# Stacks of q and k made in half batches of 8 heads, the later ones inside the self-attention

## What was changed

The six groups of a stack are put in another order, so that the three parts of q of one group run follow each other. Columns of the weights of q and k are sorted on VectorE once, so that a projection of 128 rows holds 8 heads with the heads innermost; in DRAM a row of a stack is then one run of 8 heads x 512 tokens, 8 KB. A half batch of 8 heads (two units) is projected, split, stored and stacked at a time, with 3 loads for q and 6 for k. Half batches 0 to 3 are projected ahead of the attention; 4 to 7, and v of batches 2 and 3, are projected in units 1 to 8, in the four PSUM banks that the row maxima use, and the k stack holds four half batches in turn. The parts of a half batch are split by ScalarE (twice), VectorE and GpSimd. The maxima of units 0 and 1 come after the projections. The loops over batches are unrolled.

```diff
-Q_PART = (0, 0, 1, 1, 0, 2)
-K_PART = (0, 1, 0, 1, 2, 0)
+Q_PART = (0, 1, 2, 0, 1, 0)
+K_PART = (0, 0, 0, 1, 1, 2)
+Q_RUNS = ((0, 3), (3, 2), (5, 1))
+STACK_LOADS = len(Q_RUNS) + len(K_PART)
...
+KBUF = 4
...
+Q_IN = {1: 4, 3: 5, 5: 6, 7: 7}
+K_IN = {2: 4, 4: 5, 6: 6, 8: 7}
+V_IN = {3: (2, 0), 4: (2, 1), 5: (3, 0), 6: (3, 1)}
+QK_AT, V_AT, TURN_AT = 3, 11, 7
...
-    kst = sb("kst", NB * H * S, BF16, R_K, MROWS)
+    kst = sb("kst", KBUF * HB * S, BF16, R_K, MROWS)
...
-    scr = [nc.dram_tensor(f"scr{n}", [NB, D, 3, S], BF16).ap() for n in "qk"]
+    scr = [nc.dram_tensor(f"scr{n}", [NHB, 3, P, S], BF16).ap() for n in "qk"]
...
+        def store_parts(hb):
+            for qk in range(2):
+                sp.wait_ge(s_p3[hb % 2], hb // 2 * 2 + qk + 1)
+                sp.dma_start(scr[qk][hb].rearrange("r p t -> p r t"),
+                             parts[hb % 2][qk][:, :].rearrange("p (r t) -> p r t", r=3)).then_inc(s_st[hb % 2][qk], 16)
+
+        def load_stacks(hb):
+
+            if hb >= KBUF:
...
+                sp.wait_ge(s_exp, HG * QT * 2 * (hb - KBUF + 1))
...
+            at = hb * HB * S
+            sp.wait_ge(s_st[hb % 2][0], 16 * (hb // 2 + 1))
+            for g, n in Q_RUNS:
+                sp.dma_start(qst[HD * g:HD * (g + n), at:at + HB * S],
+                             scr[0][hb, 0:n].rearrange("r (d h) t -> (r d) (h t)", d=HD)).then_inc(s_stack[hb % 2], 16)
+            at = hb % KBUF * HB * S
+            sp.wait_ge(s_st[hb % 2][1], 16 * (hb // 2 + 1))
+            for g, r in enumerate(K_PART):
+                sp.dma_start(kst[HD * g:HD * (g + 1), at:at + HB * S],
+                             scr[1][hb, r].rearrange("(d h) t -> d (h t)", d=HD)).then_inc(s_stack[hb % 2], 16)
...
+        store_parts(0)
+        load_stacks(0)
+        store_parts(1)
+        load_stacks(1)
+        load_x(2)
+        load_x(3)
+        store_parts(2)
...
-        def make_stacks(b):
-            for qk in range(2):
-                sp.wait_ge(s_p3, 2 * b + qk + 1)
-                sp.dma_start(scr[qk][ds(b, 1)].rearrange("b (m p) r t -> p (b m) (r t)", p=P),
-                             parts[qk][:, :].rearrange("p (m a) -> p m a", m=KD)).then_inc(s_st[qk], 16)
-            sp.wait_ge(s_stack, 192 * b)
-            for qk, stack, part in ((0, qst, Q_PART), (1, kst, K_PART)):
-                sp.wait_ge(s_st[qk], 16 * (b + 1))
-                for g, r in enumerate(part):
-                    sp.dma_start(stack[HD * g:HD * g + HD, ds(b * H * S, H * S)].rearrange("d (h t) -> d h t", h=H),
-                                 scr[qk][ds(b, 1), :, r].rearrange("b (h d) t -> d (b h) t", d=HD)).then_inc(s_stack, 16)
...
-        for b in range(NB - 1):
-            make_stacks(b)
-        max_rows(0, 0)
-        make_stacks(NB - 1)
-        with sp.Fori(0, NB - 1) as b:
-            for j in range(NU):
-                max_rows(NU * b + j + 1, j + 1)
+        max_rows(0)
+        load_stacks(2)
+        max_rows(1)
+        store_parts(3)
+        max_rows(2)
+        load_stacks(3)
+        for w in range(3, NUN - 3):
+            max_rows(w)
+            if 4 <= w < 12 and w % 2 == 0:
+                store_parts(2 + w // 2)
+            if 4 <= w < 12 and w % 2 == 1:
+                load_stacks(2 + w // 2)
...
+        def part1(hb, qk):
+            act.wait_ge(s_mready, ready("qk"[qk], hb))
+            if hb >= 2:
+                act.wait_ge(s_st[hb % 2][qk], 16 * (hb // 2))
+            act.activation(parts[hb % 2][qk][:, 0:S], ps[:, ring_bank("qk"[qk], hb), :], ACT.Copy,
+                           scale=SCALE if qk == 0 else 1.0).then_inc(s_p1, 1)
+
+        def part2(hb, qk):
+            act.wait_ge(s_mfree, ready("qk"[qk], hb))
+            act.activation(parts[hb % 2][qk][:, S:2 * S], tmp[hb % 2][qk][:, :], ACT.Copy).then_inc(s_p2, 1)
...
+                if u in Q_IN and n == 6:
+                    part1(Q_IN[u], 0)
+                if u in Q_IN and n == 9:
+                    part2(Q_IN[u], 0)
...
+        def rest_of_part1(hb, qk):
+            dve.wait_ge(s_p1, 2 * hb + qk + 1)
+            if hb >= 2:
+                dve.wait_ge(s_p3[hb % 2], hb // 2 * 2)
             dve.scalar_tensor_tensor(
-                out=tmp[qk][:, :].rearrange("p (m t) -> p m t", m=KD), in0=ps[:, at:at + 2, :],
-                scalar=SCALE if qk == 0 else 1.0,
-                in1=parts[qk][:, :].rearrange("p (m r t) -> p m r t", m=KD, r=3)[:, :, 0, :],
-                op0=ALU.mult, op1=ALU.subtract).then_inc(s_r1, 1)
-
-        def row_max(w, k, j):
-            if k == 0 and not (isinstance(w, int) and w < 2):
+                out=tmp[hb % 2][qk][:, :], in0=ps[:, ring_bank("qk"[qk], hb), :],
+                scalar=SCALE if qk == 0 else 1.0, in1=parts[hb % 2][qk][:, 0:S],
+                op0=ALU.mult, op1=ALU.subtract).then_inc(s_mfree, 1)
+
+        def v_out(b, i):
+            dve.wait_ge(s_mready, ready("v", b, i))
+            dve.tensor_copy(vall[:, (b * QT + 2 * i) * D:(b * QT + 2 * i + 2) * D],
+                            ps[:, ring_bank("v", b, i), :]).then_inc(s_mfree, 1)
...
+        def unit_maxima(w):
+            for k in range(MT):
+                row_max(w, k)
+                if k == QK_AT and w - 2 in Q_IN:
+                    rest_of_part1(Q_IN[w - 2], 0)
+                if k == QK_AT and w - 2 in K_IN:
+                    rest_of_part1(K_IN[w - 2], 1)
+                if k == V_AT and w - 2 in V_IN:
+                    v_out(*V_IN[w - 2])
+                if k == TURN_AT and w > 0:
+                    max_T(w - 1)
+
+        for qk, (w_s, w_p) in enumerate(((wq_s, wq_p), (wk_s, wk_p))):
+            dve.wait_ge(s_w[qk], 16)
+            dve.tensor_copy(w_p[:, :].rearrange("p (a d h) -> p a d h", d=HD, h=HB),
+                            w_s[:, :].rearrange("p (a h d) -> p a d h", d=HD, h=HB)).then_inc(s_turn, 1)
...
+            ring_free("qk"[qk], hb)
+            for k in range(KD):
+                mm = pe.matmul(ps[:, ring_bank("qk"[qk], hb), :],
+                               (wq_p, wk_p)[qk][:, k * D + m * P:k * D + (m + 1) * P],
+                               xTb[b][:, k * S:(k + 1) * S], start=(k == 0), stop=(k == KD - 1))
+            mm.then_inc(s_mready, 1)
+
+        def project_v(b, i):
+
+            if (b, i) == (0, 0):
+                pe.wait_ge(s_w[2], 16)
+            ring_free("v", b, i)
+            for half in range(2):
                 for k in range(KD):
-                    if which < 2:
-                        mm = pe.matmul(ps[:, at + i, :], (wq_s, wk_s)[which][:, k * D + i * P:k * D + (i + 1) * P],
-                                       xTb[b][:, k * S:(k + 1) * S], start=(k == 0), stop=(k == KD - 1))
-                    else:
-                        mm = pe.matmul(ps[:, at + i // 2, (i % 2) * D:(i % 2 + 1) * D],
-                                       xTb[b][:, k * S + i * P:k * S + (i + 1) * P],
-                                       wv_s[:, k * D:(k + 1) * D], start=(k == 0), stop=(k == KD - 1))
-                if i == (KD if which < 2 else QT) - 1:
-                    mm.then_inc(s_proj, 1)
-                between()
-
-        for b in range(NB):
-            w, at = b - 2, [0]
-
-            def between():
-
-                for _ in range((0, 2, 3)[which] if w == 0 else 2 if w == 1 else 0):
-                    if at[0] == 0 and w == 0:
-                        pe.wait_ge(s_ident, 3)
-                        pe.wait_ge(s_stack, 192)
-                    if at[0] == 8 and w == 1:
-                        max_turn(0, 0)
-                    if at[0] < MT:
-                        max_half(w, at[0], w)
-                        at[0] += 1
-            for which in range(3):
-                project(b, which, between)
+                    t = k * S + (2 * i + half) * P
+                    mm = pe.matmul(ps[:, ring_bank("v", b, i), half * D:(half + 1) * D], xTb[b][:, t:t + P],
+                                   wv_s[:, k * D:(k + 1) * D], start=(k == 0), stop=(k == KD - 1))
+            mm.then_inc(s_mready, 1)
+
+        for hb in range(4):
+            if hb >= 2:
+                for i in range(2):
+                    project_v(hb - 2, i)
+            for qk in range(2):
+                project(hb, qk)
+        pe.wait_ge(s_ident, 3)
...
+            max_half(w, k)
+            if k == QK_AT and w - 2 in Q_IN:
+                project(Q_IN[w - 2], 0)
+            if k == QK_AT and w - 2 in K_IN:
+                project(K_IN[w - 2], 1)
+            if k == V_AT and w - 2 in V_IN:
+                project_v(*V_IN[w - 2])
...
-        with pe.Fori(0, NB - 1) as b:
-            for j in range(NU):
-                unit(NU * b + j, b, j, False)
-        for j in range(NU):
-            unit(NU * (NB - 1) + j, NB - 1, j, True)
+        for u in range(NUN):
+            unit(u)
```

More of the change, by code:

```diff
@@ L49, with ring_order @@
 NO_TOKEN = 2 * T
+HB = H // 2
+NHB = 2 * NB
+NUN = NB * NU
+KBUF = 4
+MT = HG * (S // P)
+Q_IN = {1: 4, 3: 5, 5: 6, 7: 7}
```

(264 more changed lines are left out.)

93 lines of the change are left out of this document (33 added, 60 removed).

## The computation

```python
def _L0_attn_ref(x, w_q, w_k, w_v, w_o):        # x: 4 x 512 x 256
    q = x @ w_q.T; k = x @ w_k.T; v = x @ w_v.T
    q, k, v = (a.reshape(B, S, 16, 16) for a in (q, k, v))
    scores = jnp.einsum('bqhd,bkhd->bhqk', q, k) * 16 ** (-0.5)
    weights = jax.nn.softmax(scores, axis=-1)
    out = jnp.einsum('bhqk,bkhd->bqhd', weights, v)
    return out.reshape(B, S, 256) @ w_o.T
x = _layernorm(x + _L0_attn_ref(x, ...))
```

## Baseline

| | before |
|---|---|
| time, median of 3 runs | 889.71 us (887.09 to 896.5) |
| profiled execution, its own time | 889.74 us |
| its span | 888.0 us |
| TensorE busy, share of the span | 686.3 us, 77% |
| VectorE busy | 349.9 us, 39% |
| ScalarE busy | 285.8 us, 32% |
| DMA packets | 75777, 103.61 MB |
| packets under 2 KB | 60637 |
| granted TensorE clock, mean of the span | 0.888 |

### Profiler output for the unedited kernel

One profiled execution on the slowest core, in us unless ns is written; L12 is line 12 of the kernel. 1 busy time (PEld: TensorE's weight loads), 2 busy tenths in 40 slices (PEclk: granted clock), 3 DMA queues, 4 the chain that ended last, 5 costly groups with the idle time before them and its releaser, 6 DMA issues.

```text
span 888.0 us, 13256 instructions
## 1 busy us (share of the span) xinstructions
PE 686.3 (77%) x4099; PEld 449.1 (51%) x4100; DVE 349.9 (39%) x750; ACT 285.8 (32%) x501; POOL 212.3 (24%) x265
## 2 busy tenths in 40 slices
PE   7572266999999986764677862099999999999980
PEld 3230111322222245541213652089999999999970
DVE  2252344888888546653443875000000000000004
ACT  3220133767666643332354211011111111111112
POOL 1020100111111122112111067213333333333322
PEclk9876786999999999886689995599999999999995
DMA  6999992000001430858713722356666566656615
GB/s 207 129 170 169 141 151 32 3 1 1 1 1 44 136 53 37 134 82 130 98 53 101 250 77 50 105 161 180 175 169 177 167 173 180 174 174 175 170 45 189
DMA packets 75777, 103.61 MB, mean 117 GB/s; under 512 B 15044, under 2 KB 60637, under 8 KB 75742
## 3 DMA queue, kind: packets, MB, share of 16 engines
q1 hardware_dynamic: 63006, 90.53, 45.0%
q0 software_dynamic: 8512, 8.44, 5.8%
q10 hardware_dynamic: 4224, 4.19, 1.7%
HBM read 82.95 MB, written 21.40 MB: 118 GB/s over the span
## 4 chain that ended last, share of the span: by engine, by line
PE 64%; DMA 14%; DVE 7%; SPq 5%; POOL 4%; issue 3%; ACT 2%; DVEq 0%; ACTq 0%; POOLq 0%
PE ps L1566 16%; PE ps L1577 15%; PE ps L1288 7%; DMA scrq<-parts 7%; PE ps L1297 7%; PE ps L1233 5%; SPq L393 3%; POOL metas L664 3%; DMA qst<-mT 3%; PE ps L1381 2%; PE ps L1454 2%; PE ps L1447 2%; DMA qst<-scr_q 1%; PE ps L1413 1%; DVE xr L993 1%
## 5 line engine op out<-in xcount | busy, mean ns | idle before, releaser
L890 DVE TENSOR_REDUCE nmx<-ps 128x1 f32<-128x512 f32 x256 | 160.4, 681 | 55.0 <-PE ps L1233 55.0
L745 ACT ACTIVATE probs<-ps 128x512 f32<-128x512 f32 x256 | 133.8, 606 | 93.7 <-PE ps L1288 93.6
L1566 PEld LDWEIGHTS ps<-xtT,w1c 128*128 128x128 f32 x1248 | 147.1, 194 | 4.3 <-issue 2.4
L1566 PE MATMUL ps<-xtT,w1c 128*128 128x128 f32 x1248 | 147.6, 277 | 1.8 <-ACT xtT L845 1.8
L1577 PE MATMUL ps<-wexp,hidT 128*128 x624 | 141.0, 379 | 0.0
L1198 DVE TENSOR_SCALAR yw<-ps,mt 128x256 f32<-128x256 f32 x39 | 18.9, 484 | 292.2 <-PE ps L1577 292.2
L1577 PEld LDWEIGHTS ps<-wexp,hidT 128*128 128x128 f32 x624 | 115.6, 190 | 14.2
L1288 PE MATMUL ps<-qst,kst 99*128 (+1 forms) x256 | 96.4, 396 | 33.9 <-DMA qst<-mT 31.8
L1233 PE MATMUL ps<-kst,qst 96*128 (+1 forms) x256 | 94.6, 396 | 33.6 <-DVE nmx L890 17.3
L851 ACT ACTIVATE hidT<-ps 128x1024 f32<-128x1024 f32 x39 | 40.0, 1024 | 229.8 <-PE ps L1566 229.8
L703 POOL DMA_INDIRECT acc<-yw,mt x39 | 61.7, 1582 | 172.0 <-DVE yw L1198 172.0
(11 more groups left out here) (162 smaller groups left out, 668.1 us busy)
## 6 DMA issues: line engine op xcount, KB each, us to landing
w1c<-in_w1T SPq DMA_DIRECT2D x39, 1024.0 KB
wexp<-in_w2T SPq DMA_DIRECT2D x8, 1024.0 KB, 5.5
qst<-scrq SPq DMA_DIRECT2D x24, 256.0 KB, 9.2
kst<-scrk SPq DMA_DIRECT2D x24, 256.0 KB, 19.7
qst<-scr_q SPq DMA_DIRECT2D x24, 256.0 KB, 8.8
scrq<-parts SPq DMA_DIRECT2D x4, 768.0 KB, 18.1
scrk<-parts SPq DMA_DIRECT2D x4, 768.0 KB, 18.6
scr_q<-parts SPq DMA_DIRECT2D x4, 768.0 KB, 3.4
```

What stands on the lines that cost most here:

```text
L745: act.activation(probs[n % 8][:, :], ps[:, 4 + n % 3, :], ACT.Exp).then_inc(s_exp, 1)
L890: dve.tensor_reduce(nmx[j % 2][:, k:k + 1], ps[:, slot, :], AX.X, ALU.max, negate=True).then_inc(s_mfree, 1)
L1566: mm = pe.matmul(ps[:, 2 * (j % 2) + f // 4, f % 4 * P:(f % 4 + 1) * P], w1c[j % 2][:, k * FF + f * P:k * FF + (f + 1) * P], xtT[j % 2][:, ...
```

## Measured

The edit saved 6.2% of the run time.

The changed kernel took 837.14 us (median of 4 runs, 832.12 to 841.58) beside 892.16 us for the kernel before on the same chip: ratio 0.9384, 95% interval 0.9303 to 0.9464. The profiled execution has a span of 829.9 us where the one before had 888.0.

A forecast was written before the change was run, and what follows sets the result against it. The prediction took DMA to bound the kernel ahead of the attention and TensorE from there. 889.7 - 81 (earlier start) + 18 (moved matmuls) + 6 (VectorE and held banks) = 833 us, range 816 to 855.

The forecast's parts named there:

- Bounded by DMA ahead of the attention: Kernel before, 50 to 80 us: DMA queues full (share 1.12) at 155 GB/s, TensorE busy only 17.7 of 30 us.
- The first scores for exponentials start only at 141.06 us: Kernel before: attention taken to begin at 141.06 us, with TensorE bounding from there, one unit every 12.0 us.
- Unit 0 near 60 us: Start of attention after the change: first stacks in by about 29 us, VectorE's splits about 37, then 22 us of maxima.
- free at 31.9 instead of 37: Ahead of the attention: VectorE's splits of half batches 1 to 3, waiting on the second store, end at about 37 us.
- 32 x 0.681 = 22: Ahead of unit 0: maxima of units 0 and 1 on VectorE, nothing beside them, 22 us.
- the forecast 81 us: Start of attention: unit 0 starts near 60 us, 81 us earlier than in the kernel before.
- Given back inside the units: Units 1 to 8: 18 us for moved matmuls, some 6 us for added VectorE operations and held PSUM banks.
- 2 x 0.73: Units 1 to 8: 16 float32 matmuls of q and k at 5.87/8 = 0.73 us each, part of the 18 us.
- 4 x 0.37: Units 1 to 8: 16 matmuls of half the columns at about 0.37 us each, part of the 18 us.
- The units after 8 stay as they are: Units after 8 and all that follows: no change in time.
- Later stacks stay hidden: Beside the units: each later stack has two units, over 24 us, for some 15 us of transfers.
- Slower because 16 runs of 8 KB spread badly: Stack loads: a half batch takes 40 us and paces the attention, time near 915 us; slower by over 1% given 0.04.

## Afterwards

### Why the prediction was right

**Main cause.** The 55 us come from the amount of stack traffic that stands in front of the first units, on SyncE's one queue, and not from the length of its runs. Before, three batches of stacks stood in front of unit 0 and the fourth in front of unit 1; in the changed kernel the maxima wait for one half batch and for the store of the second. With the loads of batches 2 and 3 of the old kernel deferred (and the store of batch 2 moved ahead of the loads of batch 1), the time fell from 892 to 860.9 us. With four half batches instead of one put ahead in the changed kernel, and TensorE made to wait for them, it rose from 837 to 872.8 us, 12 us for each. The long runs alone, in the old kernel, gave nothing (894.3 us, ratio 1.003), and the changed kernel with runs of 1 KB kept the whole gain (836.7 us). How the 55 us divide further is open: the changed kernel with four half batches ahead was still 18 us below the kernel before (872.8 beside 890.9), and no run tried the smaller pieces, the later projections or the loads of q into 48 and 32 partitions by themselves.

**Bounded by DMA ahead of the attention: right.** The changed kernel begins its first exponentials at 49.5 us instead of 110.9, with TensorE and VectorE as busy as before over the whole span.

**"The first scores for exponentials start only at 141.06 us": wrong.** That piece of the chain was unit 1. Unit 0 had started at 110.94 us, and each of the two had waited 16 us (15.8 and 16.0) for three rows of maxima, 4 KB each, that were queued behind a batch of stacks. The chain of waits lists only the pieces that ended last, and here it went through unit 1's wait for its rows; the timeline, or the first start of the exponentials on ScalarE (111.64 us), would have told. So the start came 61.5 us earlier and not 81, and 16.0 us more were won by a second wait that vanished, which the prediction had not seen as one: 77.5 us in all.

**Unit 0 near 60 us: 10.5 us too late.** It is 49.5 us. The second store had landed by 30.5 us and VectorE was free at 31.9 instead of 37. The maxima of units 0 and 1 took about 18 us, not 32 x 0.681 = 22: eight reductions in a row took 4.86 us, 0.61 us each, though each is listed at 0.68. That the forecast 81 us lie near the measured 77.5 is luck. Taking the start of unit 1 for that of unit 0 counted the 14.1 us that unit 0 itself ran before unit 1's wait as a gain, and the start forecast 10.5 us too late took most of that off again: 81.1 - 14.1 + 10.5 = 77.5.

**Given back inside the units: mechanism right, size too small.** The prediction had 24 us, 18 of the matmuls that move into units 1 to 8 and 6 of a PSUM bank that is held until ScalarE has read it. A unit without inserted work takes 11.69 us, one with a q or k projection 14.31, one with half of v besides 16.04: 8 x 2.62 + 4 x 1.73 = 27.9 us. Without all inserted work the kernel took 809.4 us, 27.7 less. The split: the two float32 matmuls of a projection are 1.72 us, not 2 x 0.73, and the four of half a v 1.73 us, not 4 x 0.37: 20.7 us instead of 18. The prediction had divided the first 5.87 us of the kernel before by eight, but that is four matmuls with two records on TensorE each, and slow ones: the next eight records took 3.60 us. So 0.73 came near the true 0.86 by luck. Another 0.9 us a projection is TensorE and VectorE standing still while a PSUM bank waits for ScalarE. Taking that ScalarE operation two exponentials earlier showed it: the unit fell from 14.3 to 13.3 us and the attention ended 7.4 us earlier (829.0 us, one run, where four of the changed kernel took 832.1 to 841.6). That is 7 us of bank waits where 6 were forecast.

**"The units after 8 stay as they are": nearly.** They went from 11.95 to 11.69 us, 2.9 us over units 2 to 15. Two units that were already unrolled in the old kernel took 11.77 us, which points to the unrolling for most of it; no run tried it alone, and 0.08 us a unit is left unexplained.

**Left out of the sum: the slow start after a wait.** Between the last products of unit 0, at 124.01 us, and those of unit 1, at 154.41, the old kernel took 30.4 us, of which 16.0 were the wait. The other 14.4 are 2.7 more than a unit of 11.69 us. In the first part of that unit the granted clock was 0.50, 1.2 GHz instead of 2.4, after TensorE had stood still for 16 us (window, its us, busy us of PE, PEld, DVE, ACT and POOL, PEclk, DMA share, GB/s):

```profile
141.06:146.72 5.66, 5.66 (x14) 1.83 (x14) 3.46 (x5) 3.80 (x7) 0.00 (x0) 0.50 0.01 1
```

The changed kernel has no such wait ahead of unit 1, and gains these 2.7 us as well. Its unit 0 starts as slowly as the old one: 13.1 us in both, from the first scores for exponentials to the last products.

**Later stacks stay hidden: right.** With the inserted work gone and the loads kept, units ran at 11.69 us throughout. The deferred whole batches of the old kernel cost its units behind the first 3.4 us of waiting in all. The stores of the later half batches cost nothing either: with ScalarE's operation two exponentials earlier, units with inserted work and these stores took 13.3 us, no more than 11.69 and the 1.72 us of matmuls.

**Slower because 16 runs of 8 KB spread badly: did not come.** A half batch, stores and loads, takes 12 us for 2.4 MB; 40 were needed.

The sum by the measured terms: -61.5 (start of unit 0) - 16.0 (wait ahead of unit 1) - 2.7 (slow start after it) - 2.9 (shorter units) + 27.9 (inserted work) = -55.2 us, which is what the attention ended earlier. The spans differ by 2.9 us more behind it, which stays open.

The Trainium skill bears on two of these points. Its page "DMA: Bandwidth & Descriptors", section "Queues, rings and completion order", has descriptors consumed in ring order on each DMA engine; the traces agree: in the kernel before, the rows of maxima landed in 1.7 us at the median and in up to 17.7 us behind a batch of stacks. The same page, section "Specifications", puts the least transfer for line rate at 512 B; by that runs of 1 KB and of 8 KB should load alike, and both went at about 120 GB/s.

### What to carry to other kernels

Before making a transfer faster, ask how much of it the first consumer needs: here order and amount decided, and the run length nothing. On a shared in-order queue a small late load pays for every large one issued ahead of it, so keep the pieces in front of it shorter than its slack. When work is put into a stage paced by another engine, place each hand-over (here ScalarE's copy out of the bank) right behind its producer; two exponentials later cost 1 us each time.

### What the runs showed of the hardware

Loads into 16 partitions were no faster in runs of 8 KB than of 1 KB: about 120 GB/s both, with 2117 packets instead of 3779 over 30 us. The changed kernel moves a half batch of 2.4 MB in 12.1 us (35.12 to 47.23 in the run with four half batches ahead), 195 GB/s over stores and loads, against 155 in the kernel before from 50 to 80 us; it loads q into 48, 32 and 16 partitions at once, but whether that is the reason was not tried apart.

The records of reductions of 128x512 out of PSUM that follow each other without a wait overlap. The timeline of VectorE in the changed kernel:

```profile
33.58 4.86 DVE L966 TENSOR_REDUCE nmx<-ps 128x1 f32<-128x512 f32 x8
```

That is 0.61 us each, while the page lists 0.679 us as the mean of one. A sum by listed durations overstates a back-to-back run of them by a tenth.

TensorE's granted clock was 0.50 for the first 5.7 us after it had waited 16.0 us for one small load, and 1.00 from 154.41 to 166.41 us. The unit that began so took 2.7 us more than 11.69, its wait not counted.
